# A decoder's last layer: time mix, memory read and feed forward as one block, batch by batch, in place of three blocks one after the other

## The chip, the core and the metric

One Trainium2 chip, one of its cores. PE is the matrix engine (TensorE), DVE VectorE, ACT ScalarE, POOL GpSimd, SP the queue that issues the transfers. The metric is device microseconds (us) of one execution of the whole kernel; less is better.

## The reference, cut to what matters

Two layers over `x` of 4 batches x 256 tokens x 256 features, each of three parts, each part added to `x` and normed. The first layer (retention, cross attention, experts) is the same before and after. The second layer is what the change moves. `fq` stands for rounding to 8-bit floats.

```python
# time mix
xx = concat([x[:, 1:2], x[:, :-1]], axis=1) - x
k, r = (x + xx * mix_k) @ Wk.T, (x + xx * mix_r) @ Wr.T          # 352 hidden
w = exp(-exp(time_decay))
state_t = state_{t-1} * w + relu(k_t); out_t = state_t * r_t      # a scan over 256 tokens, per batch
out = layernorm(out @ Wv.T) * ln_gamma + ln_beta
x = layernorm(x + out)
# memory read: 512 memory tokens for each batch
attn = softmax(where(mask, x @ mem.T / 16, -1e30))
x = layernorm(x + attn @ mem)
# feed forward, 1024 hidden
a = gelu(fq(x) @ fq(Wg)) * (fq(x) @ fq(Wu))
x = layernorm(x + fq(a) @ fq(Wl))
```

Nothing in these three parts crosses from one batch to another.

## The kernel before, in words

The kernel is a row of blocks with a barrier between two of them. In each block every engine runs its own list of instructions in the order in which the code writes them, and waits on semaphores for the others. `X` holds the tokens as 8 tiles of 128 (two for a batch); it is one buffer for the whole kernel. The last three blocks are called from `build`, after the experts (`mixture`):

- `time_mix` works over all 1024 tokens at each step. PE turns `X` to features by tokens (L1964) and ACT copies it to `mix_xT` (L2008). DVE forms the mixed inputs (L2025 to L2034), a decay plane `mix_A` (L2041) and, for the next block, the masks (L2046, L2047). PE projects k and r hidden chunk by hidden chunk (L1975), ACT takes relu of k (L2012), DVE runs the scan over 1024 columns with the decay zeroed at each batch's start (L2051) and multiplies with r (L2055). PE forms the outputs (L1987) and turns the memory (L1997). DVE norms twice, two tiles at a time: statistics (L1474, L1478), the rest in L2062, L2068, L1500. POOL takes the inverse root of the variances (L1486, L1489), and at the block's start it adds `ln_beta` to all of `X` (L1949).
- `memory_read` goes tile by tile, two buffers for each step: scores on PE (L2149), mask and maximum on DVE (L2215 to L2218), exponentials on ACT (L2196), turned probabilities (L2158, L2206), the reading (L2167), its addition and norm on DVE (L2222 to L2224, L1474 to L1500).
- `feed_forward` goes by 8 hidden chunks over all tokens: gate and up on PE (L2325), two copies and a gelu on ACT (L2347 to L2353), and five instructions on DVE that multiply and round to 8-bit floats (L2368 to L2376). PE forms the result by two tiles (L2335) and ACT copies it (L2358). DVE adds and norms it (L2380, L1474 to L1500), and SP stores two tiles at a time (L2301).

DVE's chains are strict: `chain(...)` makes the next instruction wait for the end of the one before it. `norm.stats` / `norm.rsqrt` / `norm.apply` are the three parts of a norm on DVE, POOL and DVE.

Of the kernel before, what the change touches and what calls it, by code (L numbers as in the profile page):

```python
# [96 lines left out]
def build(nc, d, out):  # L97
    with ExitStack() as whole:
# [28 lines left out]
        with ExitStack() as middle:  # L127
# [1767 lines left out]
def time_mix(nc, d, g, mix, mem):  # L1895

    ctx = ExitStack()
    with ctx:
        def sb(name, shape, dt=F32):
            return ctx.enter_context(nc.sbuf_tensor("mix_" + name, shape, dt))  # L1900

        def pb(name, shape, dt=F32):
            return ctx.enter_context(nc.psum_tensor("mix_" + name, shape, dt))

        def sem(name):
            return ctx.enter_context(nc.semaphore("mix_" + name))

        X, ident, rows, bcol = g["X"], g["ident"], g["rows"], g["bcol"]
        NH = len(HC)
        wT, wvT = mix["wT"], mix["wvT"]  # L1910
        dec = sb("dec", [P, NH])
        keep = sb("keep", [P, T])
        A = sb("A", [P, NH, T])
        xT = sb("xT", [P, EC, T])
        dx = sb("dx", [P, EC, T])
        xm = sb("xm", [P, 2, EC, T])
        kk = sb("kk", [P, NH, T])
        st = sb("st", [P, NH, T])
        y = sb("y", [P, NT, E])
        xb = sb("xb", [P, NT, E])  # L1920
        pV = pb("pV", [P, 2, 512])
        pX = pb("pX", [P, 2, 512])
        pK = pb("pK", [P, 2, 512])
        pR = pb("pR", [P, 2, 512])
        s_mTp = sem("memory_turned_in_psum")
        s_mT = sem("memory_turned")
        s_dec = sem("decay_ready")
        s_keep = sem("keep_mask_ready")
# [3 lines left out]
        s_kp = sem("k_in_psum")  # L1932
        s_kk = sem("k_relu_ready")
        s_rp = sem("r_in_psum")
        s_so = sem("output_ready")
        s_vp = sem("v_in_psum")
        s_xb = sem("residual_ready")
        s_dve = sem("dve_chain")
        inner, norm = Norm(nc, g, lambda name: sem("inner_" + name)), Norm(nc, g, sem)
        block = ctx.enter_context(nc.Block())  # L1940
        TB = T // 512
        G = [range(2 * n, 2 * n + 2) for n in range(NT // 2)]

        @block.gpsimd
        def _(pool):
            nc.gpsimd.memset(keep[:, :], 1.0).then_inc(s_keep, 1)
            pool.wait_ge(s_keep, 1)
            nc.gpsimd.memset(keep[:, 0:T:S], 0.0).then_inc(s_keep, 1)
            nc.gpsimd.tensor_tensor(out=xb[:, :, :], in0=X[:, :, :], in1=row(rows, "L1_attn_ln_beta", NT),  # L1949
                                    op=ALU.add).then_inc(s_xb, 1)  # L1950
            for gi in range(len(G) + 1):
                if gi < len(G):
                    inner.rsqrt(pool, G[gi])
                if gi:
                    norm.rsqrt(pool, G[gi - 1])

        @block.tensor
        def _(pe):
            for b in range(TB):
                if b:  # L1960
                    pe.wait_ge(s_xT, b)
                for c in range(EC):
                    for t in range(4):
                        last = nc.tensor.transpose(pX[:, c, t * P:(t + 1) * P], X[:, 4 * b + t, c * P:(c + 1) * P], ident[:, :])  # L1964
                last.then_inc(s_xTp, 1)
            def project(m, hc):
                n = HC[hc]
                pp = (pK, pR)[m]
                if hc:
                    pe.wait_ge((s_kk, s_so)[m], 2 * hc)  # L1970
                for b in range(TB):
# [46 lines left out]
        def _(dve):  # L2018
# [17 lines left out]
            for b in range(TB):  # L2036
                mixed(1, b)
# [369 lines left out]
```

## Time and profile before

| | us |
|---|---|
| median of 3 runs (921.21 to 922.51) | 922.24 |
| the profiled execution's own time | 922.26 |
| its span, first to last instruction | 920.1 |
| the three last blocks in it, from 755.3 to the end | 164.8 |

The page lists busy time of each engine over the whole span: PE 709.8, DVE 721.7, ACT 463.1, POOL 324.4 us. It says nothing of a stage; for that the trace is asked for a stretch. In a stretch three views are read one after the other: busy time by engine, who waited for whom, and the order of the instructions with their starts, lengths and the idle time ahead of each. An engine's row with "x4" holds four instructions in a row.
### The profile page before, as it was taken

To read this page: it belongs to the slowest core of one execution; us is meant where nothing else is said; L and a number is where in the kernel's file an instruction comes from. 1 tells how busy PE (TensorE), PEld (TensorE's weight loads), DVE (VectorE), ACT (ScalarE), POOL (GpSimd) and SP (SyncE) were. 2 spreads that over 40 slices of the span, in tenths; PEclk is the share of its full clock that TensorE was granted. 3 is DMA by queue.
4 is the path that set the end of the run, shared out by engine and by line. 5 is a ranking of instruction groups with operands and counts; after the bars stand their busy time and mean duration, and the time that the engine had idled before them with its cause. 6 is when DMAs were issued, how large, how long until landed. Compare 5 with 4: busy or idle time off the path is not lost. (4 is left out here: it accounts for less than half of the span.)

```text
span 920.1 us, 14746 instructions
## 1 busy us (share of the span) xinstructions
PE 709.8 (77%) x4979; PEld 416.1 (45%) x4979; DVE 721.7 (78%) x1562; ACT 463.1 (50%) x538; POOL 324.4 (35%) x232
## 2 busy tenths in 40 slices
PE   5999998656777767677677757999999987949653
PEld 4677766542333333233233326565555553626312
DVE  2868779867999999899899953687685879646396
ACT  5233140546888888788888861323231321213471
POOL 4002302302777877677767773000000020210002
PEclk9999898787887897878788867899997988979786
DMA  7200003102555565555545552500000000000001
GB/s 202 72 25 1 1 1 88 27 1 43 107 105 103 104 110 103 98 102 105 104 92 103 103 93 100 187 1 0 1 0 1 0 1 1 0 1 0 1 0 46
DMA packets 153559, 51.37 MB, mean 56 GB/s; under 512 B 137662, under 2 KB 152602, under 8 KB 153498
## 3 DMA queue, kind: packets, MB, share of 16 engines
q1 hardware_dynamic: 152954, 50.11, 25.5%
q8 instruction: 29, 0.48, 0.2%
q10 hardware_dynamic: 544, 0.52, 0.2%
q14 instruction: 32, 0.26, 0.1%
HBM read 16.01 MB, written 1.05 MB: 19 GB/s over the span
## 5 line engine op out<-in xcount | busy, mean ns | idle before, releaser
L1238 DVE TENSOR_SCALAR_CACHE_REDUCE att_sc<-att_pS 128x1024 f32<-128x1024 f32 x256 | 310.1, 1216 | 5.1 <-ACT att_pr L1295 2.3
L1295 ACT ACTIVATE att_pr<-att_sc,att_nb,sq_all 128x2048 uint8<-128x2048 f32 x128 | 268.0, 2094 | 52.8 <-DVE att_nb L1250 52.8
L1176 POOL CAST att_pt<-att_pk 128x2048 bf16<-128x2048 uint8 x128 | 242.4, 1896 | 115.9 <-DMA att_pk<-att_pr 113.3
L1198 PE MATMUL att_pS<-kT,qT 128*128 128x512 bf16 x512 | 192.9, 467 | 94.3 <-DVE att_sc L1238 85.8
L1198 PEld LDWEIGHTS att_pS<-kT,qT 128*128 (+1 forms) x512 | 30.8, 101 | 183.6 <-issue 124.5
L1209 PEld LDWEIGHTS att_pO<-V,att_pt 128*128 128x128 bf16 x2048 | 75.7, 101 | 53.5 <-issue 27.5
L1486 POOL TENSOR_SCALAR rstd<-mv 128x2 f32<-128x2 f32 (+1 forms) x26 | 6.3, 243 | 259.4 <-DVE mv L1478 259.4
L1209 PE MATMUL att_pO<-V,att_pt 128*128 128x16 bf16 x2048 | 73.5, 172 | 8.7 <-POOL att_pt L1176 8.7
L1744 ACT ACTIVATE moe_h<-moe_pU,bcol 128x512 f32<-128x512 f32 x32 | 22.0, 688 | 98.9 <-PE moe_pU L1640 98.9
L1640 PE MATMUL moe_pU<-moe_xT,wup 128*128 128x512 f32 x128 | 64.2, 628 | 0.0
L1813 DVE SCALAR_TENSOR_TENSOR moe_az<-moe_pZ,bcol,moe_h 128x512 f32<-128x512 f32 x32 | 24.0, 749 | 30.7 <-ACT moe_tz L1760 30.5
L1663 PE MATMUL moe_pE<-wdn,moe_hh 128*128 128x256 f32 x192 | 45.8, 381 | 2.4 <-DVE moe_xt L1832 2.4
L1663 PEld LDWEIGHTS moe_pE<-wdn,moe_hh 128*128 128x128 f32 x192 | 35.9, 190 | 19.5 <-issue 13.6
L454 ACT ACTIVATE fr_oF<-fr_pA 128x256 f32<-128x256 f32 x16 | 6.2, 386 | 62.3 <-PE fr_pA L585 62.3
L843 DVE TENSOR_TENSOR fr_ret<-fr_pS,qT 128x768 f32<-128x768 f32 x32 | 30.6, 956 | 8.0 <-PE fr_pS L570 6.9
L1640 PEld LDWEIGHTS moe_pU<-moe_xT,wup 128*128 128x128 f32 x128 | 25.3, 203 | 22.3 <-issue 21.3
L371 POOL TENSOR_SCALAR fr_vs<-fr_vs 128x32 f32<-128x32 f32 x4 | 1.2, 311 | 92.9 <-DVE fr_vs L876 92.9
L1832 DVE SCALAR_TENSOR_TENSOR moe_xt<-moe_pE,moe_w,moe_xt 128x256 f32<-128x256 f32 x80 | 33.1, 476 | 0.5
L1648 PE MATMUL moe_pZ<-moe_h,wsw 128*128 128x512 f32 x64 | 33.2, 601 | 0.0
L1760 ACT ACTIVATE moe_tz<-moe_pZ,moe_bswh 128x512 f32<-128x512 f32 x32 | 22.0, 687 | 18.7 <-PE moe_pZ L1648 18.7
L585 PE MATMUL fr_pA<-fr_ret,fr_vext 128*32 128x128 f32 x384 | 28.8, 288 | 1.1 <-DVE fr_ret L843 1.1
L572 PE MATMUL fr_pS<-fr_qs,fr_ks 32*128 32x256 f32 x128 | 24.0, 452 | 3.8 <-DVE fr_vext L834 3.2
(302 smaller groups left out, 1210.8 us busy)
## 6 DMA issues: line engine op xcount, KB each, us to landing
wdn<-in_ctx SPq DMA_DIRECT2D x4, 512.0 KB, 4.3
att_pk<-att_pr SPq DMA_TRANSPOSE x128, 3.1
ffn_wf<-in_L_ffn_w_gating SPq DMA_DIRECT2D x2, 1024.0 KB, 6.0
mem<-in_ctx SPq DMA_DIRECT2D x4, 512.0 KB, 9.3
ffn_wf<-in_L_ffn_w_linear SPq DMA_DIRECT2D x1, 1024.0 KB, 9.5
out<-X SPq DMA_DIRECT2D x4, 256.0 KB, 2.1
X<-in_x SPq DMA_DIRECT2D x1, 768.0 KB, 8.5
wup<-in_L_ffn_Wup SPq DMA_DIRECT2D x2, 384.0 KB
```

What stands on the lines that cost most here:

```text
L572: last = nc.tensor.matmul(pS[:, 2 * (p % 2) + b, 0:S], k[:, 0:P], q, start=True, stop=True)
L585: last = nc.tensor.matmul(pF[o, min(part, 1), :], vext[:, part // 2, h, :], r, start=(part < 2), stop=(part != 1))
L843: nc.vector.tensor_tensor(out=ret[:, p % 2, :, :], in0=pS[:, 2 * (p % 2):2 * (p % 2) + 2, 0:S + P], in1=D[:, h:h + 3:2, :], op=ALU.mult).t ...
L1176: nc.gpsimd.tensor_copy(pt[:, r, :].rearrange("p (j b q) -> p j b q", b=2, q=P), pk[:, r, :, :].bitcast(U8).rearrange("p j (q b) -> p j b ...
L1198: last = nc.tensor.matmul(pS[:, half, n * 512:(n + 1) * 512], qT[:, h, bass.ds((2 * i + c) * P, P)], kT[:, h // 2, k0:k0 + 512], start=Tru ...
L1209: last = nc.tensor.matmul(pO[:, c, h * HD:(h + 1) * HD], pt[:, u % R, k * P:(k + 1) * P], V[:, k, h * HD:(h + 1) * HD], start=(k == 0), st ...
L1238: nc.vector.tensor_scalar(sc[:, r, half * HK:(half + 1) * HK], pS[:, half, :], 1.0, None, ALU.mult, ALU.max, accum_out=mx[:, r, half:half ...
L1295: nc.scalar.activation(pr[:, r, :], sc[:, r, :], ACT.Exp, bias=nb[:, r:r + 1], scale=sq[:, bass.ds(gu, 1)], accum_out=den[:, c, h:h + 1]). ...
L1640: last = nc.tensor.matmul(pU[:, k % 2, :], wup[:, c, n, :], xT[:, it % 2, c, :], start=(c == 0), stop=(c == EC - 1))
L1648: nc.tensor.matmul(pZ[:, :], wsw[:, min(n, N), :], h0[:, k % 3, :], start=True, stop=True).then_inc(s_z, 1)
L1663: last = nc.tensor.matmul(o, hh[:, k % 4, t * P:(t + 1) * P], wdn[:, n, :], start=True, stop=True)
L1832: ins = nc.vector.scalar_tensor_tensor(out=x, in0=o, scalar=w[:, it % 2, t, n:n + 1], in1=x if n else X[:, ch * CT + t, :], op0=ALU.mult, ...
```

## The change

The three functions become one, `last_layer`, one block without barriers inside. It works by batch (256 tokens), as a pipeline of seven slots: slot s does the time mix T of batch s, the memory read M of batch s-1, the feed forward F of batch s-2, and the ending N (last matmul, addition, norm, store) of batch s-3. A slot's steps are written on each engine in a fixed order in which the stages alternate. Tiles shrink to one batch: the scan covers the three hidden chunks of a batch in one instruction of 768 columns, PSUM has one bank for turned tiles, three for k and r (the outputs reuse one), two for scores (turned probabilities and the reading reuse them), one for gate (the result reuses it) and one for up. The 1024-column activations on DVE now hold four hidden chunks of one batch instead of one chunk of four batches. `xb`, the sum with `ln_beta`, is made batch by batch on POOL at the end of a slot. The memory is turned in the slots of T.

```diff
@@ build
-            time_mix(nc, d, g, mix, mem)
-            memory_read(nc, d, g, mem)
-        feed_forward(nc, g, out)
+            last_layer(nc, d, g, mix, mem, out)
@@ last_layer (new), PE's order; T, M, F, N are t, m, f, p
+            for s in SLOTS:
+                t, m, f, p = stages(s)
+                if t is not None:
+                    project(t)
+                if m is not None:
+                    pe.wait_ge(s_tx, m + 1)
+                    turn(m, *free, s_x2p)
+                if p is not None:
+                    linear(p)
+                if m is not None:
+                    scores(m)
+                if f is not None:
+                    pe.wait_ge(s_mx, f + 1)
+                    turn(f, *free, s_x3p)
+                    gate_up(f, 0)
+                    gate_up(f, 1)
+                if t is not None:
+                    outputs(t)
+                if f is not None:
+                    gate_up(f, 2)
+                if m is not None:
+                    turn_probabilities(m, 0)
+                    turn_probabilities(m, 1)
+                if t is not None:
+                    turn_memory(t, 0, *free)
+                if f is not None:
+                    gate_up(f, 3)
+                if t is not None:
+                    turn_memory(t, 1, *free)
+                if m is not None:
+                    read(m)
+                if t is not None and t + 2 < B:
+                    turn(t + 2, *free, s_xTp)
+            def linear(b):
+                pe.wait_ge(s_a8, 2 * b + 2)
+                pe.wait_ge(s_gb, NP * b + NP)
@@ DVE's order
+            mixed(0)
+            constants()
+            masks()
+            for s in SLOTS:
+                t, m, f, p = stages(s)
+                if t is not None:
+                    scan(t)
+                    times_r(t)
+                if p is not None:
+                    ffn_added(p)
+                if m is not None:
+                    soften(m, 0)
+                    soften(m, 1)
+                if p is not None:
+                    ffn_normed(p)
+                if f is not None:
+                    activations(f, 0)
+                if t is not None:
+                    if f is None:
+                        mixed(t + 1)
+                    inner_stats(t)
+                    if f is not None and t + 1 < B:
+                        mixed(t + 1)
+                    mix_added(t)
+                if m is not None:
+                    read_added(m)
+                if t is not None:
+                    mix_normed(t)
+                if f is not None:
+                    activations(f, 1)
+                if m is not None:
+                    read_normed(m)
@@ POOL's order
+                if p is not None:
+                    after_ffn.rsqrt(pool, tiles(p))
+                if t is not None:
+                    inner.rsqrt(pool, tiles(t))
+                    after_mix.rsqrt(pool, tiles(t))
+                if m is not None:
+                    after_read.rsqrt(pool, tiles(m))
+                if t is not None and t + 1 < B:
+                    residual(t + 1)
@@ ACT's order, in a slot
+    relu(t)  turned_again(m)  taken(p)  rounded(f)
+    gate(f,0) up(f,0) gelu(f,0) gate(f,1) up(f,1) gelu(f,1)
+    exps(m,0) exps(m,1)  gate(f,2) up(f,2)
+    probabilities_turned(m,0) probabilities_turned(m,1)  memory_turned(t,0)
+    gate(f,3) up(f,3)  memory_turned(t,1)  gelu(f,2) gelu(f,3)  turned(t+2)
```

(The last piece stands in the code as calls under `if`, as on the other engines.)

Three places show how the rows move; of a name, `last_pX` is a turned tile, `pG`/`pU` gate and up, `pS` scores, `a` the rounded activations, `pr` the exponentials.

PE before, the end of the memory read and the start of the feed forward:

```order
L2158 MATMUL mem_pP<-ident,mem_pr 128x128 x4
L2167 MATMUL mem_pO<-mem,mem_pT 128x256 x8
L2089 UNCONDITIONAL_BRANCH
L2309 UNCONDITIONAL_BRANCH
L2316 MATMUL ffn_pX<-ident,X 128x128 x16
L2325 MATMUL ffn_pG<-ffn_x,ffn_w 128x512 x4
L2325 MATMUL ffn_pU<-ffn_x,ffn_w 128x512 x4
```

PE after, slot 4 (M of batch 3, F of batch 2, N of batch 1):

```order
L2038 MATMUL last_pX<-ident,X 128x128 x4
L2126 MATMUL last_pG<-ffn_w,last_a 128x256 x16
L2088 MATMUL last_pS<-memT,last_xT 128x512 x4
L2038 MATMUL last_pX<-ident,X 128x128 x4
L2117 MATMUL last_pG<-last_x,ffn_w 128x256 x4
L2117 MATMUL last_pU<-last_x,ffn_w 128x256 x4
```

The feed forward's last matmul of one batch now stands ahead of the next batch's scores, and these ahead of the turning and the gates of the batch between.

ACT before, from the memory read into the feed forward:

```order
L2206 ACTIVATE mem_pT<-mem_pP 128x512 x2
L2089 UNCONDITIONAL_BRANCH
L2339 UNCONDITIONAL_BRANCH
L2344 ACTIVATE ffn_x<-ffn_pX 128x2x512 x2
L2347 ACTIVATE ffn_gb<-ffn_pG 128x1024
L2351 ACT_TABLE_LOAD
L2351 ACTIVATE ffn_ge<-ffn_gb 128x1024
L2353 ACTIVATE ffn_ub<-ffn_pU 128x1024
```

ACT after, slot 4:

```order
L2219 ACTIVATE last_x<-last_pX 128x512
L2223 ACTIVATE last_gb<-last_pG 128x512
L2229 ACTIVATE last_ub<-last_pU 128x512
L2233 ACTIVATE last_ge<-last_gb 128x512
L2223 ACTIVATE last_gb<-last_pG 128x512
L2229 ACTIVATE last_ub<-last_pU 128x512
L2233 ACTIVATE last_ge<-last_gb 128x512
L2205 ACT_TABLE_LOAD
L2205 ACTIVATE last_pr,last_den<-last_sm,last_mx 128x512 x2
L2223 ACTIVATE last_gb<-last_pG 128x512
L2229 ACTIVATE last_ub<-last_pU 128x512
L2212 ACTIVATE last_pT<-last_pS 128x512 x2
```

The exponentials of the memory read stand between gelus of the feed forward, with a table load before them; in the three blocks together there was one such load, now there are seven.

DVE before, the feed forward's activations, chunk after chunk:

```order
L2368 TENSOR_TENSOR ffn_ab<-ffn_ge,ffn_ub 128x1024
L2373 TENSOR_SCALAR ffn_am<-ffn_ab 128x1024
L2374 TENSOR_SCALAR ffn_am<-ffn_am 128x1024
L2375 TENSOR_TENSOR ffn_af<-ffn_ab,ffn_am 128x1024
L2376 TENSOR_TENSOR ffn_a<-ffn_af,ffn_am 128x1024
```

DVE after, slot 4:

```order
L2360 TENSOR_SCALAR last_mx<-last_mx 128x1
L1498 TENSOR_SCALAR X<-X,mv,rstd 128x256 x2
L2381 TENSOR_TENSOR last_ab<-last_ge,last_ub 128x1024
L2383 TENSOR_SCALAR last_am<-last_ab 128x1024
L2384 TENSOR_SCALAR last_am<-last_am 128x1024
L2385 TENSOR_TENSOR last_af<-last_ab,last_am 128x1024
L2388 TENSOR_TENSOR last_a<-last_af,last_am 128x1024
L2365 RECIPROCAL last_den<-last_den 128x2
L2366 TENSOR_SCALAR last_den<-last_den,valid 128x2
L2368 SCALAR_TENSOR_TENSOR X<-last_pS,last_den,X 128x256 x2
L1472 BN_STATS stats<-X 128x6 x2
```

The same five instructions, half of a batch's activations, now stand between the softening and the addition of another batch's memory read.

## Rows read from the trace of the kernel before

**Rows 1.** Windows view: from:to, length, busy of PE, PEld, DVE, ACT, POOL, PEclk, DMA, GB/s.

```profile
755.00:920.00 165.00, 110.39 (x432) 65.14 (x432) 109.59 (x223) 51.23 (x71) 22.14 (x35) 0.82 0.02 7
```

**Rows 2.** Waits view, 755 to 920: us in total, times, longest.

```profile
DVE mem_s L2215 <- PE mem_pS L2149: 13.5, 6, 7.2
DVE ffn_ab L2368 <- ACT ffn_ub L2353: 12.2, 1, 12.2
```

**Rows 3.** Timeline of POOL and DVE, the stretch's first and last: start, us, instruction, [idle before].

```profile
756.41 4.51 POOL L1949 TENSOR_TENSOR mix_xb<-X,rows 128x2048 f32<-128x2048 f32 x1
...
758.42 2.53 DVE L2033 TENSOR_TENSOR mix_dx<-mix_xT 128x4 f32<-128x4 f32 x1 [3.34 <-ACT mix_xT L2008]
...
916.78 0.74 DVE L1500 TENSOR_SCALAR X<-X,mv,rstd 128x256 f32<-128x256 f32 x2 [0.60 <-POOL rstd L1489]
```

**Rows 4.** Timeline of DVE between, in order of time.

```profile
771.10 1.23 DVE L2046 TENSOR_SCALAR neg<-mask 128x2048 f32<-128x2048 uint8 x1
...
774.44 2.28 DVE L2051 TENSOR_TENSOR_SCAN mix_st<-mix_A,mix_kk 128x1024 f32<-128x1024 f32 x1
...
796.02 0.84 DVE L2062 SCALAR_TENSOR_TENSOR mix_y<-mix_pV,mv,rows 128x256 f32<-128x256 f32 x2
...
798.76 0.73 DVE L1474 BATCH_NORM_STATS2 stats<-mix_pX 128x6 f32<-128x256 f32 x2
...
809.28 0.73 DVE L1500 TENSOR_SCALAR X<-mix_y,mv,rstd 128x256 f32<-128x256 f32 x2 [1.14 <-POOL rstd L1489]
...
821.84 0.69 DVE L2215 TENSOR_TENSOR mem_s<-mem_pS,neg 128x512 f32<-128x512 f32 x1 [7.17 <-PE mem_pS L2149]
...
823.28 0.15 DVE L2218 TENSOR_SCALAR mem_mx<-mem_mx 128x1 f32<-128x1 f32 x1
...
835.00 0.16 DVE L2222 RECIPROCAL mem_den<-mem_den 128x1 f32<-128x1 f32 x1 [0.57 <-PE mem_pO L2167]
...
836.86 0.66 DVE L2215 TENSOR_TENSOR mem_s<-mem_pS,neg 128x512 f32<-128x512 f32 x1
...
871.25 0.69 DVE L2368 TENSOR_TENSOR ffn_ab<-ffn_ge,ffn_ub 128x1024 bf16<-128x1024 bf16 x1 [12.24 <-ACT ffn_ub L2353]
...
875.31 0.68 DVE L2368 TENSOR_TENSOR ffn_ab<-ffn_ge,ffn_ub 128x1024 bf16<-128x1024 bf16 x1
...
909.22 0.69 DVE L2380 TENSOR_TENSOR X<-ffn_yb,X 128x512 f32<-128x512 bf16 x1 [0.94 <-ACT ffn_yb L2358]
...
910.89 0.70 DVE L1500 TENSOR_SCALAR X<-X,mv,rstd 128x256 f32<-128x256 f32 x2
```

**Rows 5.** Timeline of PE.

```profile
763.58 5.74 PE L1975 MATMUL mix_pK<-mix_xm,mix_wT 128*128 128x512 f32 x8 [3.18 <-DVE mix_xm L2025]
769.16 3.60 PE L1975 MATMUL mix_pR<-mix_xm,mix_wT 128*128 128x512 f32 x8
...
800.05 1.04 PE L1997 MATMUL mix_pK<-ident,mem 128*128 128x128 f32 x8
...
872.12 1.04 PE L2325 MATMUL ffn_pG<-ffn_x,ffn_w 128*128 128x512 fp8e4 x4
```

**Rows 6.** Windows view of PE alone: from:to, length, busy, PEclk, DMA, GB/s.

```profile
859.00:865.00 6.00, 3.45 (x17) 0.57 0.01 3
...
870.00:880.00 10.00, 6.13 (x26) 0.99 0.00 1
...
890.00:900.00 10.00, 3.32 (x11) 0.53 0.00 0
```

**Rows 7.** Timeline of ACT.

```profile
867.89 1.28 ACT L2351 ACT_TABLE_LOAD   x1
...
873.97 1.02 ACT L2347 ACTIVATE ffn_gb<-ffn_pG 128x1024 bf16<-128x1024 f32 x1
...
876.88 1.02 ACT L2347 ACTIVATE ffn_gb<-ffn_pG 128x1024 bf16<-128x1024 f32 x1
...
908.59 0.60 ACT L2358 ACTIVATE ffn_yb<-ffn_pY 128x512 bf16<-128x512 f32 x1 [2.10 <-PE ffn_pY L2335]
```

More of the change, by code:

```diff
@@ L1892, in _, with last_layer @@
                 final_norm(tiles)
-def time_mix(nc, d, g, mix, mem):
+def last_layer(nc, d, g, mix, tokens, out):
+    NH = len(HC)
+    MT = MEM // P
+    FC = FH // P
+    NP = 4
     ctx = ExitStack()
@@ L1942, in time_mix @@
[L1942 to L1955, printed above, removed]
@@ L2276, in feed_forward @@
+        s_mx = sem("memory_read_normed")
+        s_x3p = sem("x3T_in_psum")
         s_x8 = sem("x8_ready")
@@ L2304, in _, with residual @@
         @block.gpsimd
         def _(pool):
-            for tiles in G:
-                norm.rsqrt(pool, tiles)
+            nc.gpsimd.memset(kk[:, NH - 1, :], 0.0).then_inc(s_zero, 1)
+            def residual(b):
+                nc.gpsimd.tensor_tensor(out=xb[:, :, :], in0=xs(b), in1=row(rows, "L1_attn_ln_beta", 2), op=ALU.add).then_inc(s_xb, 1)
+            residual(0)
+            for s in SLOTS:
[9 more added lines that the diff above has]
+                    residual(t + 1)
@@ new lines, in turn_probabilities, with read @@
+            def turn_probabilities(b, t):
+                pe.wait_ge(s_p, 2 * b + t + 1)
+                for k in range(MT):
+                    last = nc.tensor.transpose(pS[:, t, k * P:(k + 1) * P], pr[:, t, k * P:(k + 1) * P], ident[:, :])
+                last.then_inc(s_pp, 1)
+            def read(b):
+                pe.wait_ge(s_pT, 2 * b + 2)
+                for t in range(2):
+                    for k in range(MT):
+                        last = nc.tensor.matmul(pO[:, t * E:(t + 1) * E], pT[:, t, k * P:(k + 1) * P], mem[:, MT * b + k, :],
+                                                start=(k == 0), stop=(k == MT - 1))
+                last.then_inc(s_o, 1)
@@ new lines, in _ @@
+            act.wait_ge(s_dec, 1)
+            nc.scalar.activation(dec[:, :], dec[:, :], ACT.Exp, scale=-1.0).then_inc(s_dec, 1)
+            turned(0)
+            turned(1)
+            for s in SLOTS:
+                t, m, f, p = stages(s)
+                if t is not None:
+                    relu(t)
+                if m is not None:
+                    turned_again(m)
+                if p is not None:
+                    taken(p)
+                if f is not None:
+                    rounded(f)
+                    for j in range(2):
+                        gate(f, j)
+                        up(f, j)
+                        gelu(f, j)
+                if m is not None:
+                    exps(m, 0)
+                    exps(m, 1)
+                if f is not None:
+                    gate(f, 2)
+                    up(f, 2)
+                if m is not None:
+                    probabilities_turned(m, 0)
+                    probabilities_turned(m, 1)
+                if t is not None:
+                    memory_turned(t, 0)
+                if f is not None:
+                    gate(f, 3)
+                    up(f, 3)
+                if t is not None:
+                    memory_turned(t, 1)
+                if f is not None:
+                    gelu(f, 2)
+                    gelu(f, 3)
+                if t is not None and t + 2 < B:
+                    turned(t + 2)
```

653 lines of the change are left out of this document (289 added, 364 removed).

## The prediction

> **What bounds the kernel now.** The change touches the last 165 us alone, so I read that stretch. First the windows [rows 1]: DVE is busy 109.6 of 165 us, PE 110.4 at a mean clock of 0.82, ACT 51.2. No engine is full. DVE's list runs from 758.42 to 917.52 [rows 3], 159.1 us for some 110 us of work, so it stands still for about 49 us. Next, who holds it up [rows 2]: scores of the memory read 13.5 us, 12.2 us once at the feed forward's start; the other waits are shorter. So the stretch is bound by three chains in turn, each with DVE in it and each unable to fill DVE. The change can save at most what DVE stands still, and I price it as DVE's new list: start, plus work, plus waits.
>
> **DVE's work, per batch** [rows 4]. Scan: 2.28 for 1024 columns, so 1.75 for 768. Times r: one pass of 256 and one of 512 columns, 0.69 at 512, so 1.1. Mixed inputs: 2.5 (a subtraction of 510 columns at 0.7, four passes of 256 at 0.42, half of a pair's 0.84, a small one). Inner statistics 1.05 and the rest of the mix with its statistics 2.75 (798.76 less 796.02). Softening 1.6 a tile (821.84 to 823.43), 3.2. Reading added: 1.86 with one tile's addition (835.00 to 836.86), so 2.3 with two. Activations 4.06 a round (871.25 to 875.31), two rounds, 8.1: same columns, same count as before. Feed forward added 1.7 (909.22 to 910.89). Three norms applied at 0.7. That is 26.6 a batch, 106.5 in all. Added once: masks 3.4 (771.10 to 774.44, now ahead of the first scan) and decay planes 1.0, an estimate from passes of this size. Sum 110.9: the change saves DVE no work, it can only save waits.
>
> **Prices of the other engines.** PE, at the upper level of its clock [rows 5]: 8 records of 512 columns in 32 bits take 3.43 from start to start, so a matmul of 256 costs 0.43; the projection of a batch (12) 5.2, outputs (6) 2.6, scores (4 of 512) 3.44, reading (8) 3.44, four turned tiles 0.52. Gate and up of one step are 8 matmuls of 0.11 (0.91 for four of twice the size), the last matmul 16 of them, 1.75. At the lower level all double; a group that starts low and ends high pays 2.3 (the row at 763.58 took 5.74, not 3.43). What the clock did: 0.99 in a stretch with 6.1 of 10 us busy, 0.53 in one with 3.3 of 10, 0.57 in the one that follows an idle PE, between the two blocks [rows 6]. ACT [rows 7]: 0.60 a copy of 512 columns; gate, up and gelu of one step 1.64 (2.91 for twice the size, less 0.42 each); two exponentials 1.5, an estimate from the copy and its summing; a table load 1.28. POOL's root, where nothing covers it, leaves DVE idle for 1.1 [rows 4].
>
> **The walk, slot by slot** (clock of the trace; DVE's wait in each). A start is the latest of what the instruction waits for; 0.1 is added behind each PE group for its drain.
>
> Start: four turned tiles at the lower level 1.0 from 755.4, copy 0.6, so DVE starts at 757.05. Its first inputs, planes and masks end at 764.05. PE projects from 759.6, low first and then high: 5.2 + 2.3, to 767.1, relu to 767.8. DVE waits 3.75. Slot 0: 9.85 of work; roots are bare twice, 2.45 of waits; end 780.1. Slot 1: k of batch 1 stands behind outputs, the turned memory and the next tiles in PE's list and is there at 782.3: wait 2.2. Work 16.05, bare roots 1.5; end 799.85. Slot 2: k at 801.8, wait 1.95. Then scores, turn and rounding of F(0) end at 807.1, and the first two gelus with one table load at 812.3, while softening is done at 807.85: wait 4.5. Work 24.15; end 830.45. The reading of M(1) ends at 822.0, 0.7 before DVE asks for it. Slot 3: the last matmul of F(0) waits for activations that end at 829.75, then scores, turn, gates; gelus at 840.1 against DVE free at 839.0. Waits 1.15, a bare root 1.1, reading 0.7; work 24.1; end 857.55.
>
> Slots 4 to 6 have no time mix to fill the gaps, and one chain runs from batch to batch [the order on PE and ACT]. From the end of F(1)'s activations at 856.85: PE has been nearly idle since 849.8 (the reading of M(2)), so I take a low start: last matmul 3.4 (1.65 of the 2.3), copy, DVE adds at 861.05 (wait 3.5); scores of M(3) behind it to 864.35; turn, rounding, gates, two steps on ACT to 869.5 (wait 2.8); table load, exponentials, gate and up of step 2, two turned probabilities, to 874.5; reading 3.44 to 878.1 (wait 4.5). Work 16.75; end 885.1. Slot 5: last matmul of F(2) at the lower level to 887.9 (wait 3.5), a bare root 1.1, gelus of F(3) at 893.9 (wait 1.75); work 10.55; end 902.05. Slot 6: last matmul at the lower level 3.4 and copy (wait 4.2), a bare root 1.1, work 2.45; end 909.8.
>
> Sum: 757.05 + 110.9 of work + 41.8 of waits = 909.8, against 917.5. From DVE's end to the span's end 2.6 as before (the store): **span 912.4**. The profiled execution's own time was 922.26 at a span of 920.1, and that time is the median within 0.02; so +2.16 gives **914.6 us**, 7.7 less, or -0.8%.
>
> **What is hidden, and what if not.** ACT has about 64 us of work, POOL less than before, in 155 us: neither fills. What POOL's sum costs: before, DVE's 4-column instruction took 2.53 and ended with POOL's 4.51 us sum [rows 3], so the two engines held each other up. The sum is now cut in four of about 1.15. The first runs before DVE starts, two fall into DVE's waits for k, the fourth into activations of slot 2: 0 to +1.15; I take 0, as the nearest row is of another kind of pass. Stores of batches 0 to 2 leave early; only the last one's 2 us is bare, as before. Six more table loads: of these 7.7 us only those of slots 3 and 4 lie on the path, and the sum has them. A switch of tables showed nothing beyond the load: it started 0.02 after the copy before it ended (867.87) [rows 7].
>
> The Trainium skill (ScalarE: Activation LUTs, What ACT_TABLE_LOAD costs) speaks against this order: it states some 1.38 us of drain beside a load of 1.28 for every change of set, and advises doing all of one set before switching. The trace agrees on the load and shows no drain. By the page the three switches on the path (slots 2, 3, 4) would add about 4.1, an estimate, and the time would be near 919.
>
> **Bounds.** Clock at the upper level where I took the lower: slot 4 -2.3, slot 5 -2.6 (last matmul, turn, first gate), slot 6 -1.65: -6.5, so 908. Clock at the lower level where I took the upper: outputs of slot 0 +2.6 after 3.6 us of idle, reading of slot 4 +3.4 in a stretch where PE is busy about half the time; with POOL +1.15: +7.1, so 921.8. Both ends come from the rows' two levels; I stay between them because PE's idle times in slots 4 to 6 are 6 us and more, as long as the one between the blocks before, and the others are 3.6 us and shorter.
>
> **Rivals.**
> 1. *PE stays fast in the tail*: all as above, but its short groups in slots 4 to 6 keep the clock at 2.4 GHz. For it: 0.99 at 60% busy. Against: 0.53 at 33%; slot 5 has about 6 us of PE work in 17. Time 905 to 910, chance 0.22.
> 2. *A table switch costs more than its load*, as if ACT emptied first: 1.28 again for each of three switches on the path, +3.8: 918.4. The trace shows the opposite at its only switch, but there the copy was awaited anyway. Chance 0.1. (The drain of the Trainium skill, ScalarE: Activation LUTs, would be this case.)
> 3. *PE becomes the bound in slots 1 to 3, and it is slower than before.* PE's own list is 17.7, 22 and 23 us in these slots at the upper level, against slots of 20, 30 and 27 us. If the many short waits hold the clock at 0.5, the lists double, and the slots become 35, 44 and 46: +48, 963. It turns to a loss as soon as slots 1 to 3 spend some 8 us beyond the walk, that is, with a sixth of them at the lower level on the path. Against it: a PE that is behind is busy without a break, and such a stretch brought the clock up for the price of 2.3 us [rows 5]. Chance 0.08, mostly for mild forms just above 922.
> 4. *The overlap does not come about*: a wait on a buffer that I overlooked puts slots in series, as six one-bank buffers in PSUM make possible. What I follow by the order has none; each such wait costs a PE group and a copy, 2 to 4 us per slot, so 920 to 928. Chance 0.08.
>
> **How the numbers follow.** The forecast (910 to 918) has 0.47, rival 1 0.22, rival 2 0.1, rivals 3 and 4 0.08 each, and 0.05 stays for a time under 905, if DVE's waits in slots 4 to 6 are mostly my double counting. The range reaches from 905 to 921: rival 1 and the bounds. About 0.2% (1.8 us, so 920.4 to 924.1) is what a measurement of this kernel tells from no change. Faster than that: forecast, rivals 1 and 2, the low rest, a little of 4: 0.84. Same: the upper bound and half of 4: 0.08. Slower: 0.08.
>
> **What would show it.** In the profile after: DVE's busy time in the stretch near 110, and about 42 us idle; first scan near 768; slot ends (the reading's norm) near 800, 830, 858 and 885; the first activations of F(0) some 4.5 us after the softening; in slot 4 a wait of 4 to 5 us for the reading behind exponentials; PE's clock near 0.5 in the last 25 us and near 1.0 in slots 1 to 3; last matmul 3.4 us; seven table loads of 1.28. It is wrong if DVE waits for PE in slots 1 to 3 beyond the scans' 2 us, if ACT idles around its loads, or if a DVE pass is longer beside POOL's sums.

## The result, and the profile after

The changed kernel takes 915.9 us (median of 4 runs, 915.4 to 916.83), the kernel before 922.34 beside it: a ratio of 0.9935, 95% interval 0.992 to 0.9949. That is 6.4 us less, -0.7%; the prediction said 914.6 (905 to 921). The profiled execution of the changed kernel took 916.83 at a span of 915.1.

The windows view of the last block (from:to, length, busy of PE, PEld, DVE, ACT, POOL, PEclk, DMA, GB/s), first the whole, then slots 1 to 6, answers to [rows 1]:

```profile
755.00:915.00 160.00, 111.15 (x540) 80.52 (x540) 109.78 (x230) 61.53 (x111) 22.22 (x36) 0.86 0.02 7
780.00:800.00 20.00, 18.47 (x89) 14.28 (x88) 16.70 (x40) 5.87 (x12) 4.64 (x8) 1.00 0.00 1
800.00:830.00 30.00, 23.27 (x124) 17.35 (x122) 23.61 (x49) 16.75 (x29) 5.65 (x8) 1.00 0.00 1
830.00:860.00 30.00, 22.07 (x115) 15.63 (x116) 24.18 (x53) 14.01 (x25) 4.40 (x8) 0.84 0.03 10
860.00:887.00 27.00, 17.39 (x79) 11.39 (x76) 15.07 (x31) 12.67 (x22) 2.36 (x4) 0.82 0.03 10
887.00:900.00 13.00, 8.35 (x52) 5.70 (x52) 7.31 (x15) 7.40 (x14) 0.93 (x2) 0.83 0.06 20
900.00:915.00 15.00, 3.59 (x16) 2.24 (x16) 6.76 (x13) 0.60 (x1) 0.93 (x2) 0.67 0.05 17
```

DVE is busy 109.78 us, as before (109.59), in a stretch that is 5 us shorter. PE's clock is 1.00 in slots 1 and 2 and 0.67 to 0.84 from slot 3 on. Who held DVE up, in us, times and the longest, answers to [rows 2]:

```profile
DVE X L2394 <- ACT last_yb L2239: 12.1, 4, 4.4
DVE last_ab L2381 <- ACT last_ge L2233: 10.3, 4, 4.7
DVE last_den L2365 <- PE last_pS L2102: 5.6, 2, 5.4
DVE last_st L2319 <- ACT last_kk L2192: 5.6, 3, 3.6
```

The wait of 12.2 us at the feed forward's start and the 13.5 us for scores are gone. The largest are now short and many: the last product of the feed forward (12.1 in 4), its gelus (10.3 in 4), the reading (5.4 once). The argument below rests on nine rows of DVE's timeline (start, length, instruction, in brackets the idle time ahead of it), which answer to [rows 3, 4]:

```profile
755.53 0.30 DVE L2289 TENSOR_TENSOR last_dx<-last_xT 128x2 f32<-128x2 f32 x1 [1.60 <-ACT last_xT L2178]
...
765.96 1.76 DVE L2319 TENSOR_TENSOR_SCAN last_st<-last_A,last_kk 128x768 f32<-128x768 f32 x1 [3.63 <-ACT last_kk L2192]
...
773.21 0.76 DVE L1472 BATCH_NORM_STATS2 stats<-last_pK 128x6 f32<-128x256 f32 x2 [2.06 <-PE last_pK L2077]
...
779.38 1.68 DVE L1498 TENSOR_SCALAR X<-last_y,mv,rstd 128x256 f32<-128x256 f32 x2 [1.14 <-POOL rstd L1487]
...
811.98 0.69 DVE L2381 TENSOR_TENSOR last_ab<-last_ge,last_ub 128x1024 bf16<-128x1024 bf16 x1 [4.68 <-ACT last_ge L2233]
...
826.82 2.17 DVE L2385 TENSOR_TENSOR last_af<-last_ab,last_am 128x1024 f32<-128x1024 bf16 x1
...
842.02 0.69 DVE L2381 TENSOR_TENSOR last_ab<-last_ge,last_ub 128x1024 bf16<-128x1024 bf16 x1 [2.26 <-ACT last_ge L2233]
...
862.84 0.69 DVE L2394 TENSOR_TENSOR X<-last_yb,X 128x512 f32<-128x512 bf16 x1 [3.55 <-ACT last_yb L2239]
...
881.05 0.17 DVE L2365 RECIPROCAL last_den<-last_den 128x2 f32<-128x2 f32 x1 [5.41 <-PE last_pS L2102]
```

and on seven of PE's timeline, to be read beside [rows 5]: the block's first turn, the outputs of batch 0, the last products of the four batches and, behind the second of them, the scores of batch 3.

```profile
754.24 0.63 PE L2038 MATMUL last_pX<-ident,X 128*128 128x128 f32 x4 [2.85 <-PEq L1514]
...
768.83 4.35 PE L2077 MATMUL last_pK<-mix_wvT,last_st 128*128 128x256 f32 x12 [3.53 <-DVE last_st L2325]
...
830.30 3.37 PE L2126 MATMUL last_pG<-ffn_w,last_a 128*128 128x256 bf16 x16 [3.32 <-DVE last_a L2388]
...
858.58 3.60 PE L2126 MATMUL last_pG<-ffn_w,last_a 128*128 128x256 bf16 x16 [2.93 <-DVE last_a L2388]
861.97 4.63 PE L2088 MATMUL last_pS<-memT,last_xT 128*128 128x512 f32 x8
...
887.54 3.60 PE L2126 MATMUL last_pG<-ffn_w,last_a 128*128 128x256 bf16 x16 [6.59 <-DVE last_a L2388]
...
904.56 3.59 PE L2126 MATMUL last_pG<-ffn_w,last_a 128*128 128x256 bf16 x16 [6.73 <-DVE last_a L2388]
```

The outputs and every last product stand behind idle time, and every one took longer than at PE's upper level (2.6 and 1.75 by the prediction's prices).

### The profile page after: what moved, and what is told of

It reads as the page before. It is cut to its first block and busy times, and to the rows that moved or that the text cites. A ratio compares the mean times of both kernels' runs of the same rounds, so it can differ in the third digit from the quotient of the medians.

```text
span 915.1 us, 15007 instructions
## 1 busy us (share of the span) xinstructions
PE 702.0 (77%) x5049; PEld 431.9 (47%) x5091; DVE 722.0 (79%) x1570; ACT 473.8 (52%) x580; POOL 324.8 (35%) x234
## 5 line engine op out<-in xcount | busy, mean ns | idle before, releaser
L1196 PE MATMUL att_pS<-kT,qT 128*128 128x512 bf16 x470 | 182.2, 470 | 102.9 <-DVE att_sc L1236 94.2
L841 DVE TENSOR_TENSOR fr_ret<-fr_pS,qT 128x768 f32<-128x768 f32 x32 | 30.6, 956 | 8.9 <-PE fr_pS L568 8.3
L1638 PEld LDWEIGHTS moe_pU<-moe_xT,wup 128*128 128x128 f32 x128 | 24.8, 199 | 21.7 <-issue 20.8
L2126 PE MATMUL last_pG<-ffn_w,last_a 128*128 128x256 bf16 x64 | 14.2, 415 | 19.6 <-DVE last_a L2388 19.6
```

The lines of the kernel that those rows point to most:

```text
L841: nc.vector.tensor_tensor(out=ret[:, p % 2, :, :], in0=pS[:, 2 * (p % 2):2 * (p % 2) + 2, 0:S + P], in1=D[:, h:h + 3:2, :], op=ALU.mult).t ...
L1196: last = nc.tensor.matmul(pS[:, half, n * 512:(n + 1) * 512], qT[:, h, bass.ds((2 * i + c) * P, P)], kT[:, h // 2, k0:k0 + 512], start=Tru ...
L1638: last = nc.tensor.matmul(pU[:, k % 2, :], wup[:, c, n, :], xT[:, it % 2, c, :], start=(c == 0), stop=(c == EC - 1))
L2126: last = nc.tensor.matmul(pY[:, t * E:(t + 1) * E], a8[:, hc, t * P:(t + 1) * P], lin(hc), start=(hc == 0), stop=(hc == FC - 1))
```

## Experiments

Eight runs are edits of the changed kernel, four repeat the two kernels. Each ratio is to the kernel before, run beside it. Since the work ahead of the last block shifts its start from execution to execution (between 750.4 and 757.7 in these traces), I give beside each median the **stretch**: from PE's first turn of X to the span's end, 160.9 us in the changed kernel (754.24 to 915.1).

**How well does the stretch repeat?** Both kernels again, unchanged.

> The kernel before, unchanged, for a second trace. The last stretch runs from TensorE's first turn of X to the span's end: 164.7 us in the first trace (755.38 to 920.1). One theory: this stretch repeats within 0.5 us and the start of it scatters by 1 to 2 us from execution to execution. Rival: the stretch itself scatters by 2 us or more with the state of TensorE's clock, so that one pair of traces can't say what the change is worth inside the block.

> The kernel before, a third trace. As for the second: 164.7 us within 0.5, or scattered by 2 us and more.

> The changed kernel, unchanged, for a second trace and a median beside the traces of before on the same chip. Its stretch was 160.9 us in the first trace (754.24 to 915.1), 3.9 us shorter than before, while the medians differ by 6.4. Theory: the stretch repeats within 1 us, and the block's own gain is 4 us, the rest is a start that came early by chance. Rival: the matmul groups that stand behind an idle TensorE (the outputs of batch 0, the last products, the scores of batch 3) run at either level of its clock from one execution to the next, the stretch scatters from 157 to 161, and the median's 6.4 us is the block's gain.

> The changed kernel, a third trace. As for the second: 160.9 us within 1 us, or scattered from 157 to 161.

The first turn of the second trace of before, from which its stretch is counted:

```profile
753.93 1.47 PE L1964 MATMUL mix_pX<-ident,X 128*128 128x128 f32 x8 [2.85 <-PEq L1516]
```

Before: 164.7 (755.38 to 920.1), 166.4 and 166.3 (753.93 to 920.3, 753.70 to 920.0). After: 160.9, 160.9 (754.27 to 915.2) and 160.8 (755.71 to 916.5). The block's own gain is thus 3.8 to 5.6 us, 4.9 between the means; the second comparison gave a ratio of 0.9936 [0.9913, 0.9958], with medians 4.6 us apart (916.43 and 921.02). The rest of the median's 6.4 is nothing that the traces show to be the block's. The rival on the clock is right in the parts and wrong in the sum. In the third trace of after, the outputs of batch 0 and the last product of F(0) ran at other levels than in the first:

```profile
770.23 5.49 PE L2077 MATMUL last_pK<-mix_wvT,last_st 128*128 128x256 f32 x12 [3.53 <-DVE last_st L2325]
...
833.27 1.92 PE L2126 MATMUL last_pG<-ffn_w,last_a 128*128 128x256 bf16 x16 [3.31 <-DVE last_a L2388]
```

5.49 in place of 4.35 us, and 1.92 in place of 3.37, behind the same idle time: slots 0 and 1 are 1.4 longer than in the first trace and slot 3 is 1.4 shorter, so what the first lost the second gave back, and the stretch stayed within 0.15. The two need not cancel: in the trace of e4, further down, 5.49 comes with 3.58.

**e1: PE kept busy ahead of the last products.** Matmuls that nobody reads fill PE's idle time there.

```diff
+            def warm(p, n):
+                pe.wait_ge(s_ub, NP * (p + 1))
+                for _ in range(n):
+                    nc.tensor.matmul(pU[:, :], wb[:, 0, 0:P], wb[:, 0, 0:512], start=True, stop=True)
...
                 if p is not None:
+                    warm(p, 12 if m is not None else 26)
                     linear(p)
```

(In slot 4 another 12 stand ahead of the turn of M.)

> The changed kernel (915.9 us) with matmuls that nobody reads put into PE's list in slots 3 to 6, ahead of each last matmul of the feed forward, where PE stood idle for 3 to 7 us; everything else is the same. Theory (the low clock that PE has after its idle times in the tail is on the path): last matmuls fall from 3.4-3.6 to about 1.75 us, scores of slot 4 from 4.6 to 3.6, so slot 3 -1.6, slot 4 -3 to -4, slot 5 -2.1, slot 6 -1.8: about 907.5 us (905 to 910). Rival (the tail is bound by DVE and ACT, PE's speed is covered): 914 to 916.

909.57 us (908.6 to 909.83), ratio 0.9866 [0.9836, 0.9895]; stretch 153.5, 7.4 less. PE's timeline in slot 4, and the waits for the last products:

```profile
857.53 1.92 PE L2126 MATMUL last_pG<-ffn_w,last_a 128*128 128x256 bf16 x16 [0.80 <-DVE last_a L2396]
```

```profile
DVE X L2402 <- ACT last_yb L2247: 6.5, 3, 2.7
```

A last product takes 1.92 in place of 3.37 to 3.60, the scores behind it 3.60 in place of 4.63, and 12.1 us of waits become 6.5. Slots 4, 5 and 6 are 2.5, 1.8 and 1.7 shorter, and slot 3 is 1.4 shorter. So the lower level of the clock in the tail was real, and in slots 4 to 6 it costs about what the walk put between its forecast and rival 1 (2.3, 2.6 and 1.65). The median misses 907.5 by 2 us, the stretch by 1; the reading of slot 4 still waits 5.6 there.

**e2: no table loads.** tanh shares a table with the exponentials; the gelu's shape is left out.

```diff
-ACT.Gelu_apprx_tanh
+ACT.Tanh
```

> The changed kernel with tanh in place of the feed forward's gelu, which leaves the gelu's shape out of the computation: tanh is in the table that the exponentials use, so the seven table loads go and every pass keeps its size. Theory (a switch costs its load of 1.28 us and only slots 2 and 4 have one on the path, slot 3 gains 0.2): -2.6 to -2.9, 913.2 us. Rival (a switch also empties ACT, about as long again, or all seven count): -5 to -9, 907 to 911. Rival (all loads lie in ACT's idle time): 915.5 to 916.

915.39 us (912.76 to 917.6), ratio 0.9921 [0.9896, 0.9945]. The median alone doesn't tell it from the changed kernel. In the trace the stretch is 157.9 (757.72 to 915.6), 3.0 less; the wait for the first gelus fell from 4.68 to 3.26, that for the reading of slot 4 from 5.41 to 3.06. PE ahead of that reading, and the reading's wait:

```profile
874.78 1.36 PE L2095 MATMUL last_pS<-ident,last_pr 128*128 128x128 f32 x8 [0.58 <-ACT last_pr L2205]
...
881.26 0.17 DVE L2365 RECIPROCAL last_den<-last_den 128x2 f32<-128x2 f32 x1 [3.06 <-PE last_pS L2102]
```

One load of 1.28 stood ahead of each of the two waits. At the first gelus 1.4 went. At the reading 2.35 went, and not all of it is the load. In the changed kernel PE idles 2.01 us ahead of the turned probabilities, here 0.58, and its groups up to the reading's end are shorter (the probabilities 1.36 in place of 1.82, gate and up 0.60 in place of 1.06). But the trace of e3, the next run, has the load and the same 2.01 us of idle, and the shorter groups too:

```profile
871.27 1.36 PE L2095 MATMUL last_pS<-ident,last_pr 128*128 128x128 f32 x8 [2.01 <-ACT last_pr L2205]
...
877.75 0.17 DVE L2365 RECIPROCAL last_den<-last_den 128x2 f32<-128x2 f32 x1 [4.49 <-PE last_pS L2102]
```

Beside that 4.49, e2's wait is 1.4 shorter, as at the first gelus. So a switch costs some 1.4 us where it is awaited, little more than its load; the other 0.9 at the reading is the level of PE's clock, which differed between executions with the load in place.

**e3: the mixed inputs ahead of the activations.** They fill DVE's wait for the first gelus of slot 2.

```diff
+                if t is not None and t + 1 < B:
+                    mixed(t + 1)
                 if f is not None:
                     activations(f, 0)
```

> The changed kernel with DVE's mixed inputs of the next batch moved ahead of the first activations, so that in slot 2 they fill 2.5 of the 4.7 us in which DVE waits for the gelus. Theory (a wait that is filled comes back at the next one): the root behind the inner statistics is bare again, 1.1, and the reading ends at 821.4 whatever DVE does, so slot 2 gains 0.9 and not 2.5: 915.0 us. Rival (a filled wait is a gain): 913.4 us.

916.3 us (913.6 to 918.22, 10 runs), ratio 0.9944 [0.9928, 0.9959]: no gain that the median shows. The trace is of the fastest of the ten; its stretch is 157.7 (753.92 to 911.6), 3.2 less. There the wait for the gelus fell from 4.68 to 2.31, and slot 2, from scan to the reading's norm, from 28.83 to 28.02: 2.4 us less of waiting came back as POOL's root, now bare, and as a later finish of the rest, as the theory has it. The most of the 3.2 lies elsewhere. Slot 4, where the edit changes nothing, is 2.3 shorter; there the scores of batch 3 took less than the 4.63 of the changed kernel, behind the same 2.93 us of idle ahead of the last product:

```profile
860.62 3.60 PE L2088 MATMUL last_pS<-memT,last_xT 128*128 128x512 f32 x8
```

**e4: gate and up ahead of the scores.** On PE the first step of F(f) goes ahead of the scores of M(m), the second behind them.

```diff
+                    gate_up(f, 0)
                 if m is not None:
                     scores(m)
...
-                    gate_up(f, 0)
                     gate_up(f, 1)
```

(The turn of F moves with its first step.)

> The changed kernel with PE's turn and first gate and up of F placed ahead of the scores of M, the second gate and up behind them. Theory (DVE waits in slots 2 to 4 for gelus whose gates stand behind 3.5 us of scores in PE's list): slot 2 -2, slot 3 -0.4, slot 4 -0.9 and up to -1 more on the reading: 912.5 us (911.5 to 913.5). Rival (the softening then waits for the scores as long as the activations waited for the gelus): 915.5 to 917.

912.29 us (910.2 to 913.45), ratio 0.9893 [0.986, 0.9926]; stretch 157.6, 3.2 less. DVE's waits for scores and for gelus:

```profile
DVE last_sm L2358 <- PE last_pS L2088: 5.0, 3, 1.9
...
DVE last_ab L2382 <- ACT last_ge L2234: 1.1, 2, 0.7
```

The gelus' 10.3 us became 1.1; 5.0 came up at the scores. Slot 2 is 2.0 shorter and slot 3 0.4, as the theory has it. Slot 4 is 2.2 shorter, but e3 has that without this edit, so the edit's part in slot 4 is not shown. In slots 2 and 3 PE's order in the changed kernel serves the engine that is not late: softening needs the scores later than ACT needs the gates.

**e5: one stage at a time.** The same tiles and instructions, no laying of one stage between another's steps.

```diff
-        SLOTS = range(B + 3)
+        SLOTS = range(4 * B)
         def stages(s):
-            return [b if 0 <= b < B else None for b in (s, s - 1, s - 2, s - 3)]
+            return [s // 4 if k == s % 4 else None for k in range(4)]
```

(DVE also skips the mixed inputs of a batch that does not exist.)

> One slot per stage and batch (16 slots in place of 7): the tiles, the instructions and the batch-sized turns stay those of the changed kernel, but the stages of different batches no longer stand between one another's steps; of each batch time mix, read, feed forward and ending follow one another. Theory: the gain comes from the laying of one batch's steps into another's waits, so without it the block pays in full the waits of one batch alone: in the row of slots 0, 4 and 5 such waits are some 4 us for k, 5 us for the outputs and norms, 5 us for scores and reading, 5 us for the gelus and 4 us for the last product, together some 15 us a batch more than in the changed kernel: 970 us (950 to 990), which is slower than the kernel before. Rival: that whole tensors are replaced by tiles of one batch carries the gain by itself and the laying matters little: 915 to 925 us.

1016.87 us (1013.95 to 1018.81), ratio 1.1039 [1.1014, 1.1065]. The sign is the theory's, the size is 47 us beyond it. Largest waits and the block's window:

```profile
DVE last_ab L2381 <- ACT last_ge L2233: 31.5, 6, 7.9
DVE last_den L2365 <- PE last_pS L2102: 27.0, 4, 9.0
DVE last_sm L2357 <- PE last_pS L2088: 25.7, 8, 5.7
```

```profile
752.00:1013.00 261.00, 148.07 (x540) 95.18 (x540) 111.42 (x230) 63.98 (x110) 18.59 (x35) 0.72 0.01 4
```

DVE waits 144 us in all in place of 45.0, 25 us a batch more and not 15. What I left out: all sixteen roots are bare (18.2 us in place of 7.4), and PE, idle more often, has a mean clock of 0.72, so that its groups are longer too (148 us busy in place of 111). The smaller tiles in series are thus a loss of 94 us against the kernel before; the laying earns some 100.

**e6: POOL's sums earlier.** Batch 2's at the end of slot 0, batch 3's at the end of slot 1.

```diff
-                if t is not None and t + 1 < B:
-                    residual(t + 1)
+                if t == 0:
+                    residual(1)
+                    residual(2)
+                if t == 1:
+                    residual(3)
```

(The sum's tile is doubled.)

> The sum of GpSimd for the residual of batch 2 is made at the end of slot 0 and that of batch 3 at the end of slot 1 (the sum's tile is doubled for that), so none stands beside the pass over up x gelu in slot 2. Theory: that pass takes 1.23 us again in place of the 2.17 us that it took beside the sum, and nothing is late in its place: 915.0 us, -0.9. Rival: the sum only slows another pass on the path by as much, 915.9 us.

916.64 us (914.1 to 925.58, 12 runs), ratio 0.9954 [0.9931, 0.9978]; stretch 160.7, 0.1 less. DVE's norm at the end of slot 0, the scan behind it, and the pass of slot 2:

```profile
780.23 2.63 DVE L1498 TENSOR_SCALAR X<-last_y,mv,rstd 128x256 f32<-128x256 f32 x2 [1.14 <-POOL rstd L1487]
783.40 1.76 DVE L2322 TENSOR_TENSOR_SCAN last_st<-last_A,last_kk 128x768 f32<-128x768 f32 x1 [0.54 <-ACT last_kk L2195]
...
828.43 1.23 DVE L2388 TENSOR_TENSOR last_af<-last_ab,last_am 128x1024 f32<-128x1024 bf16 x1
```

The pass is 1.23 again, as the theory has it, and slot 2 shorter by 0.94. The norm beside two sums takes 2.63 in place of 1.68. The outputs of batch 0 took 5.49 us here, so the trace to compare with is the third of the changed kernel, where they did too. It has this wait for k:

```profile
785.11 1.76 DVE L2319 TENSOR_TENSOR_SCAN last_st<-last_A,last_kk 128x768 f32<-128x768 f32 x1 [1.50 <-ACT last_kk L2192]
```

1.50 became 0.54, so the wait takes up the norm's 0.95. The scores behind the later norm come later, and slots 0 and 1 are 0.4 longer together. So some 0.5 of the 0.9 is left at the end of slot 2. Slot 4, with its scores at 4.84 in place of 4.54, is 0.4 longer and takes the most of that away. So neither the theory nor the rival holds whole: about half of the gain was lost behind the later norm, and in this execution PE's clock took the most of what was left.

**e7: PE kept busy in slot 0.**

```diff
             turn(1, s_xT, 1, s_xTp)
+            heat(3)
...
                     project(t)
+                    if t == 0:
+                        heat(14)
```

(`heat(n)` is the loop of `warm` without the wait.)

> Matmuls that nobody reads are put into TensorE's two idle stretches of slot 0: 3 ahead of the first projections, 14 behind them, ahead of the outputs of batch 0. Theory: the outputs of batch 0 took 4.35 us because TensorE's clock fell while it waited 3.5 us for the scan; kept busy it takes them in 2.7 us, the statistics wait 0.4 us in place of 2.1, and the projections of batch 1, which stand behind them on TensorE, come 1.7 us earlier: 914.2 us, -1.7 (the first projections, 7.1 us, are not expected to change by more than 0.5). Rival: the wait for k of slot 1 is set by the activations and turns of ScalarE, and gives nothing: 915.9 us.

913.55 us (912.3 to 917.96), ratio 0.9924 [0.9901, 0.9947]; stretch 157.5, 3.3 less. PE's timeline:

```profile
767.55 2.86 PE L2077 MATMUL last_pK<-mix_wvT,last_st 128*128 128x256 f32 x12 [0.51 <-DVE last_st L2332]
```

The outputs take 2.86, DVE waits 0.58 in place of 2.06, and the scan of batch 1 starts 1.5 us earlier after the first: the theory. Slots 0 and 1 are 1.85 shorter together. The most of the rest, 1.7, came in slot 4, where the scores of batch 3 fell on the faster level (3.60 in place of 4.63) in this execution, as in e3; it is not the edit's. The runs reach up to 917.96, so the median alone would not carry this.

**e8: e1, e4, e6 and e7 together.**

> Together: kept-busy TensorE in slot 0 (-1.7) and ahead of the four last products (-6.3 as measured), the gates of the feed forward ahead of the scores of the read (-3.6 as measured), the residual sums two slots early (-0.9). Theory: the four touch different waits and add up: 903.4 us (900 to 907). Rival: with the gates first the last products and scores are not late any more in the same places, and half of the gates' gain is gone beside the faster TensorE: 905 to 908 us.

904.19 us (899.87 to 907.33), ratio 0.9804 [0.9778, 0.9829]; stretch 147.5, 13.4 less, where the four alone sum to 14.0. It beats both kernels: its slowest run is at 907.33. Its waits and window:

```profile
DVE X L2413 <- ACT last_yb L2258: 6.5, 3, 2.7
DVE last_sm L2376 <- PE last_pS L2091: 4.8, 4, 1.9
DVE last_st L2338 <- ACT last_kk L2211: 4.4, 2, 3.5
DVE last_den L2384 <- PE last_pS L2105: 4.4, 1, 4.4
```

```profile
755.00:904.00 149.00, 123.14 (x644) 84.81 (x649) 110.63 (x232) 61.99 (x113) 22.81 (x37) 0.96 0.02 8
```

PE's clock is 0.96 in place of 0.86, and the four largest waits, 33.6 us together in the changed kernel, are 20.1.

**Slot by slot.** The same DVE slots in nine traces, from its first pass of the block, in us (slot 5 ends with the activations of F(3), the slots ahead with their last norm):

| | slots 0 and 1 | slot 2 | slot 3 | slot 4 | slots 5 and 6 |
|---|---|---|---|---|---|
| changed kernel, first trace | 45.0 | 30.5 | 28.3 | 29.0 | 24.3 |
| changed kernel, third trace | 46.4 | 30.5 | 26.8 | 28.8 | 24.3 |
| e1 | 45.0 | 30.5 | 26.8 | 26.4 | 20.8 |
| e2 | 45.9 | 29.0 | 28.9 | 25.6 | 24.5 |
| e3 | 46.6 | 29.7 | 26.8 | 26.7 | 24.1 |
| e4 | 46.5 | 28.5 | 27.9 | 26.8 | 24.1 |
| e6 | 46.9 | 29.5 | 26.8 | 29.2 | 24.3 |
| e7 | 43.2 | 30.5 | 28.5 | 27.2 | 24.0 |
| e8 | 44.1 | 27.5 | 26.4 | 24.8 | 20.8 |

Three columns move without an edit there, with the lengths of PE's groups: slots 0 and 1 as the outputs of batch 0 take 4.35 to 5.49, slot 3 as the last product of F(0) takes 1.92 to 3.59 and the scores behind it 3.60 to 4.42, slot 4 as the scores of batch 3 take 4.54 to 4.84 or 3.60. So a whole stretch tells the worth of an edit only to some 2 us, and the slot that it touches tells more: 1.85 for e7, 2.0 for e4 in slot 2 and 0.9 for e6 there, 3.5 for e1 in slots 5 and 6. That e8's 13.4 comes near 14.0 is in part chance: in slot 4 the four alone give 6.1 and e8 4.2, and e4 and e6 alone ran with the slower outputs of slot 0, which e7's matmuls shorten.

## Why the prediction was right, and where it was not

**The time was right, the walk too short.** It gave 157.0 us from PE's first turn to the span's end (755.4 to 912.4); measured were 160.9 in all three traces. The total still fell within 1.3 us: the profiled block began at 754.24 and not at 755.38 (-1.1), 1.73 us lay around the span and not 2.16 (-0.4), and the median is 0.9 under the profiled execution. That these three cover most of the walk's 3.9 is luck; they have nothing to do with the change. Of the 7.7 us that the walk gave to the block, the traces show 3.9 in this pair and 4.9 between the means. (The items of DVE's work for a batch add up to 26.55, so to 106.2 for four and not 106.5; the slots of the walk add up to 110.9 all the same.) DVE's list, in us, by the slot ends of the forecast and of the trace:

| | forecast | measured | difference |
|---|---|---|---|
| first pass to end of slot 0 | 23.05 | 25.53 | +2.5 |
| slot 1 | 19.75 | 19.48 | -0.3 |
| slot 2 | 30.6 | 30.47 | -0.1 |
| slot 3 | 27.1 | 28.28 | +1.2 |
| slot 4 | 27.55 | 28.96 | +1.4 |
| slot 5 | 16.95 | 16.25 | -0.7 |
| slot 6 | 7.75 | 8.03 | +0.3 |
| sum | 152.75 | 157.0 | +4.25 |

**Right.** Work: 109.78 busy, forecast 110.9. The first scan's wait 3.63 (3.75), the first gelus of slot 2 4.68 (4.5), last products of slots 4 to 6 at the lower level, 3.60 (3.4), with waits of 3.55, 3.55 and 4.39 (3.5, 3.5, 4.2), gelus of slot 4 2.62 (2.8). e1 shows that the last products' lengths were the clock's, so rival 1 was out; its price of 905 to 910 is what e1 gave. Rivals 3 and 4 did not come: PE is at 1.00 in slots 1 and 2, and slots 1 to 3 took 78.2 us where the walk had 77.45, which leaves no room for slots in series; e5, with all stages in series, is the extreme. Of the signs, PE's clock came out otherwise: 0.84 in slot 3 and 0.77 over the last 25 us, where near 1.0 and near 0.5 were forecast.

**Mis-sized: PE's level where I took the upper.** I drew the line at idle times of 3.6 us and shorter, by the rows between the blocks. The outputs of batch 0 took 4.35 and not 2.6 after 3.53 us of idle: DVE waited 2.06. The last product of F(0) took 3.37 and not 1.75 after 3.32 us: gelus of slot 3 wait 2.26, not 1.15. The first was in the bounds, the second was not. The third trace has 5.49 and 1.92 there, so that behind such idle times either length occurs. The line that I drew did not hold in slot 4 either: the last product there took 3.60 behind 2.93 us of idle. And the trace of before had shown a fall behind a shorter idle time than 3.6 us, in the attention of the first layer, which I had not read. A pair of matmuls that had taken 0.60 took 1.03:

```profile
373.73 0.60 PE L1198 MATMUL att_pS<-kT,qT 128*128 128x512 bf16 x2
...
377.48 1.03 PE L1198 MATMUL att_pS<-kT,qT 128*128 128x512 bf16 x2 [3.15 <-DVE att_sc L1238]
```

The idle time between the blocks before, with which the prediction compared 6 us and more, was 4.25 (ahead of PE's first turn at 859.31).

**Mis-sized: the reading of slot 4**, 5.41 for 4.5. The walk had the load, and PE at its upper level behind it. In the trace the groups behind 2.01 us of idle ran at the lower level; in e3's trace they ran at the upper, and the wait was 4.49, the forecast. The upper bound held it (+3.4).

**Wrong: POOL's sum at 0.** The rows of the sums:

```profile
779.32 1.27 POOL L2016 TENSOR_TENSOR last_xb<-X,rows 128x512 f32<-128x512 f32 x1
...
826.40 1.50 POOL L2016 TENSOR_TENSOR last_xb<-X,rows 128x512 f32<-128x512 f32 x1
```

DVE's norm beside the first took 1.68 (0.70 alone), its pass beside the second 2.17 (1.23). The Trainium skill (SBUF — State Buffer, Who interferes with whom) states that a DVE instruction with two inputs in SBUF and a POOL one that reads SBUF exclude each other, and that the later one waits until the first has ended. The trace agrees for the pass: the sum ends at 827.90, the pass begins at 826.82 and ends at 828.99, 1.09 behind it, little less than a pass alone takes. The norm has one tensor input, so that sentence does not speak of it; that it is longer beside a sum is measured, the reason stays open. I had the bound (+1.15) and not the place. Three sums cost DVE 0.98, 0.98 and 0.94, together 2.9 us; in slots 1 and 2 the waits for k, 1.08 and 0.91 in place of 2.2 and 1.95, took two of them up. That is why those slots came out even: an error ahead of a wait is paid by the wait. e6 shows the same: there the wait for k took up the 0.95 that a second sum cost the norm.

**Table switches.** ACT's timeline at the switch of slot 4:

```profile
870.83 0.64 ACT L2233 ACTIVATE last_ge<-last_gb 128x512 bf16<-128x512 bf16 x1
871.49 1.28 ACT L2205 ACT_TABLE_LOAD   x1
872.78 0.72 ACT L2205 ACTIVATE last_pr<-last_sm,last_mx 128x512 f32<-128x512 f32 x1
```

The load starts 0.02 behind the gelu's end and the exponential 0.01 behind the load; the other six are as tight. Rival 2 fell. The Trainium skill (ScalarE: Activation LUTs, What ACT_TABLE_LOAD costs) adds a drain to a load of 1.28: the trace agrees on the load and has no drain at any of seven, and without the loads two waits behind one load each fell by 1.4.

**What stays open.** How much of the median's 6.4 us, beyond the 4.9 of the stretches, belongs to the block; how many executions of a kernel run slot 4 at which of its two lengths, since each kernel has a trace of one to three of them (e3's ten runs lie 4.6 us apart, and only the fastest has a trace); and why a norm is longer beside a sum.

## What to carry to other kernels

Smaller tiles pay only through the work that is laid into their waits: the same tiles in series lost 94 us. Walk the slowest engine's list slot by slot, and price each matmul group that follows an idle PE at both levels of its clock: here either level occurred behind 2.0 to 3.5 us of idle. Where nothing else needs PE, matmuls that nobody reads can hold it at the upper level: in e1 and e7 the groups right behind them ran there. In an interleaved order, ask of each engine which of two groups its next reader is late for, and put that one first.

## What the runs showed of the hardware that I had not expected

- Behind the same 3.3 to 3.5 us of idle PE the same group took different times from one execution to the next: 4.35 and 5.49 (outputs), 3.37 and 1.92 (last product). In three traces of the changed kernel these cancelled within 0.15 us; the scores of batch 3, at 4.63 or 3.60, moved slot 4 by some 2 us between traces of edits that do not touch it.
- A DVE norm of 0.70 us takes 1.68 beside one POOL sum of 1.27 and 2.63 beside two.
- The block's start moves by several us between executions of programs whose code ahead of it is the same, while the changed block repeated within 0.15 us in three traces and the one before within 1.7: a change of a late stage is better read from that stage, over some executions, than from the whole time, and a small edit from its own slot.
